# Where 34 one-hot lookups lie in a fused DLRM interaction and MLP kernel, who zeroes w1, and how many id slots there are

### Which function is being tuned?

```python
def reference(bottom, ids, tbl_0, ..., tbl_25, W1, b1, W2, b2, W3):   # 2048 samples, 26 features, rows of 128
    e = jnp.stack([tbl_f[ids[:, f]] for f in range(26)], axis=1)      # (2048, 26, 128)
    all_emb = jnp.concatenate([bottom[:, None, :], e], axis=1)        # (2048, 27, 128)
    gram = jnp.einsum('bfd,bgd->bfg', all_emb, all_emb)
    z = gram[:, TRIU_I, TRIU_J]                                       # 351 products of pairs
    h = jnp.concatenate([z, bottom], axis=1)                          # (2048, 479)
    h = jnp.maximum(h @ W1 + b1, 0.0)                                 # 512
    h = jnp.maximum(h @ W2 + b2, 0.0)                                 # 256
    return h @ W3
```

### Which lines change?

GpSimd no longer zeroes `w1`; VectorE does, after the row numbers. The broadcast ids have four slots instead of three. Feature 2 (`EXTRA`) is looked up from wide tile 1 on, not from 2 on, and feature 24 from wide tile 1 on, not from 0 on; where a feature isn't looked up it is gathered. The two look-ups of the first phase that stood with the first pair's first Gram halves stay there, and the following ones are drawn ahead by two places, so that they stand between the Gram halves of its second tile.

```diff
@@ -18,10 +18,10 @@
 
 SETS = ((12, 22, 19, 20, 2), (8, 17, 26, 24))
 LOOKED_UP = SETS[0] + SETS[1]
-
-EXTRA_FROM = 2
 EXTRA = len(SETS[0]) - 1
-GATHERED = [f for f in range(1, F) if f not in LOOKED_UP or f == LOOKED_UP[EXTRA]]
+
+FROM = {EXTRA: 1, len(LOOKED_UP) - 1: 1}
+GATHERED = [f for f in range(1, F) if f not in LOOKED_UP or LOOKED_UP.index(f) in FROM]
 ROW = {f: n for n, f in enumerate(GATHERED)}
 GROUP = 4
 PARTS = 2
@@ -39,16 +39,22 @@
     return runs
 
 
-GROUPS_WITH = evenly_spaced(GATHERED, GROUP)
-GROUPS_WITHOUT = evenly_spaced([f for f in GATHERED if f != LOOKED_UP[EXTRA]], GROUP)
-NG = len(GROUPS_WITH)
-assert len(GROUPS_WITHOUT) == NG
 NL = len(LOOKED_UP)
 
 
+def looked_up_in(q):
+    return [n for n in range(NL) if q >= FROM.get(n, 0)]
+
+
 def groups_of(i):
 
-    return GROUPS_WITH if i < 2 * EXTRA_FROM else GROUPS_WITHOUT
+    looked_up = [LOOKED_UP[n] for n in looked_up_in(i // 2)]
+    return evenly_spaced([f for f in GATHERED if f not in looked_up], GROUP)
+
+
+NG = len(groups_of(0))
+LAST_FROM = max(FROM.values())
+assert all(len(groups_of(2 * q)) == NG for q in range(LAST_FROM + 1))
 
 
 def gathers_until(i, g):
@@ -56,12 +62,8 @@
     return sum(len(groups_of(j)[g]) for j in range(i + 1))
 
 
-def looked_up_in(q):
-    return [n for n in range(NL) if n != EXTRA or q >= EXTRA_FROM]
-
-
-
-TABLE_ORDER = looked_up_in(0) + ([EXTRA] if EXTRA_FROM > 0 else [])
+
+TABLE_ORDER = looked_up_in(0) + sorted(FROM, key=lambda n: (FROM[n], n))
 FIRST = [0, len(SETS[0]), NL]
 SET_OF = [0] * len(SETS[0]) + [1] * len(SETS[1])
 
@@ -80,7 +82,7 @@
 PAIR = 2 * P
 WIDE = 2 * PAIR
 SLOTS = 4
-WIDE_SLOTS = 3
+WIDE_SLOTS = 4
 BUILT = 3
 RUNS = 3
 RUN = -(-WIDE // RUNS)
@@ -124,7 +126,7 @@
     SMALL_SLOTS = F * P // (VCHUNKS * P)
     LANDINGS = SMALL_SLOTS + 3
     EMBT_UNTIL = LANDINGS - 2
-    assert SMALL_SLOTS == 3 and EMBT_UNTIL >= NL0 - len(SETS[1]) and NL0 < NL <= 3 * SMALL_SLOTS
+    assert SMALL_SLOTS == 3 and EMBT_UNTIL >= len([n for n in looked_up_in(0) if n < len(SETS[0])]) and NL0 < NL <= 3 * SMALL_SLOTS
     assert VCHUNKS % 2 == 0
     PACKED = 16 * len(TRIPLES)
 
@@ -242,7 +244,7 @@
             return 2 * NUMBER[q, n] + half
 
 
-        BY_ACT = [3, 7, 11] + [h for q in range(1, NWIDE) for h in ([2 * NUMBER[q, EXTRA]] if q >= EXTRA_FROM else []) + [2 * NUMBER[q, NL - 1]]]
+        BY_ACT = [3, 7, 11] + [h for q in range(1, NWIDE) for h in ([2 * NUMBER[q, EXTRA]] if q >= FROM[EXTRA] else []) + [2 * NUMBER[q, NL - 1]]]
 
         def builds_by_dve(h):
 
@@ -250,7 +252,7 @@
 
         def first_turns(t):
 
-            return [(p, g) for p in range(2) for g in range(NG) if (1, NL0 - 4)[p] + g // 2 == t]
+            return [(p, g) for p in range(2) for g in range(NG) if (1, EMBT_UNTIL)[p] + g // 2 == t]
 
         block = ctx.enter_context(nc.Block())
 
@@ -348,7 +350,6 @@
 
             pool.iota(row_number_i[:], pattern=[[1, VCHUNKS]], base=0, channel_multiplier=VCHUNKS).then_inc(numbers_made, 1)
 
-            pool.memset(w1[:, 0:CHUNKS, :], 0.0).then_inc(w1_zero, 1)
 
 
             def gather(i, p, slot, groups, first=False):
@@ -368,7 +369,7 @@
                 gather(0, p, p, groups_of(0), True)
             for p in range(2):
                 gather(1, p, 2 + p, groups_of(1))
-            for first, end in ((1, EXTRA_FROM), (EXTRA_FROM, NPAIR_TILES // 2)):
+            for first, end in ((1, LAST_FROM), (LAST_FROM, NPAIR_TILES // 2)):
                 if first < end:
                     with pool.Fori(first, end) as d:
                         for e in range(2):
@@ -384,7 +385,7 @@
 
             def look_up(q, n, half, first=False):
                 number = NUMBER[q, n]
-                if half == 0 and (first or (q, n) == (EXTRA_FROM, EXTRA)):
+                if half == 0 and (first or q == FROM.get(n)):
                     pe.wait_ge(low_cast, TABLE_ORDER.index(n) + 1)
                 h = built(q, n, half)
                 if h in BY_ACT:
@@ -433,11 +434,12 @@
                     for h in range(HALVES):
                         grams(i - 1, 0, h, True)
                         look_up(q, *halves[h])
-                for m in range(max(len(halves), NG)):
+                ahead = HALVES if first else 0
+                for m in range(max(len(halves) - ahead, NG)):
                     if k == 0 and m < HALVES:
                         grams(i - 1, 1, m)
-                    if m < len(halves) and not (first and m < HALVES):
-                        look_up(q, *halves[m])
+                    if m + ahead < len(halves):
+                        look_up(q, *halves[m + ahead])
                     if k != 0 and m < HALVES:
                         grams(i - 1, 1, m)
                     if m < NG:
@@ -561,6 +563,7 @@
 
             dve.wait_ge(numbers_made, 1)
             dve.tensor_copy(row_number[:], row_number_i[:]).then_inc(numbers_ready, 1)
+            dve.memset(w1[:, 0:CHUNKS, :], 0.0).then_inc(w1_zero, 1)
             dve.wait_ge(numbers_ready, 1)
             for t, n in enumerate(looked_up_in(0)):
                 build_onehot(0, n, 0, True)
@@ -637,7 +640,7 @@
                     act.copy(staged[0][:, n, :], bank[:]).then_inc(looked_staged, 1)
                 else:
                     place = act.copy(embT[:, :, LOOKED_UP[n]], bank[:, 0:PAIR])
-                    if n == NL - 1:
+                    if n == max(looked_up_in(q)):
                         place.then_inc(lookup_placed, 1)
                     act.copy(staged[1][:, n - FIRST[1], :], bank[:, PAIR:WIDE]).then_inc(looked_staged, 1)
                 if number + WIDE_SLOTS < len(LOOKUPS):
@@ -646,7 +649,7 @@
             def place_lookups(q, b, k):
                 act.wait_ge(looked_staged, NUMBER[q, max(n for n in looked_up_in(q) if SET_OF[n] == k)] + 1)
                 for n, features in PLACES[k]:
-                    if n not in looked_up_in(q):
+                    if FIRST[k] + n not in looked_up_in(q):
                         continue
                     step = features[1] - features[0] if len(features) > 1 else 1
                     at = PAIR * b if k == 0 else 0
@@ -748,7 +751,7 @@
                                 if n == EARLY:
                                     place_lookups(ahead, 1, 1)
                                 stage_lookup(q, n)
-                                if n == EXTRA - 2 and q >= EXTRA_FROM:
+                                if n == EXTRA - 2 and q >= FROM[EXTRA]:
                                     build_onehot(built(q, EXTRA, 0))
 
             for h in range(HALVES):
```

### Where does the old version spend its time?

How to read it: one execution, slowest core, us unless ns; L and a number is a source line. 1 busy time by engine, 2 the same in 40 slices (tenths; PEclk the granted TensorE clock), 3 DMA queues, 4 the chain that set the end, 5 groups by cost and what they waited for, 6 DMA issues and landing times.

```text
span 379.8 us, 12565 instructions
## 1 busy us (share of the span) xinstructions
PE 326.6 (86%) x5388; PEld 259.1 (68%) x5388; DVE 222.1 (58%) x364; ACT 187.0 (49%) x321; POOL 271.5 (71%) x291
## 2 busy tenths in 40 slices
PE   0697597788999999798999999998999989849887
PEld 0475475566787778586886778686777778538676
DVE  4798699178484929199293938488384902121240
ACT  1488673264343854356333864375344854453322
POOL 7778777777777777777777777777777777777410
PEclk9999989969999999899999999999999999977999
DMA  6999836225322542334422542254422412322200
GB/s 167 249 205 241 212 93 153 77 70 154 81 76 67 132 114 66 80 85 125 113 69 75 128 110 68 77 123 100 101 74 69 104 52 69 78 73 57 57 24 5
DMA packets 32537, 38.66 MB, mean 102 GB/s; under 512 B 9790, under 2 KB 26387, under 8 KB 32481
## 3 DMA queue, kind: packets, MB, share of 16 engines
q0 software_dynamic: 9056, 18.42, 19.4%
q10 hardware_dynamic: 14148, 10.03, 11.6%
q1 hardware_dynamic: 9277, 9.39, 9.7%
HBM read 34.71 MB, written 0.01 MB: 91 GB/s over the span
## 4 chain that ended last, share of the span: by engine, by line
PE 47%; POOL 13%; DVE 11%; issue 9%; DMA 9%; ACT 7%; SPq 2%; ACTq 1%; POOLq 0%; DVEq 0%
PE looked_ps L399 15%; POOL rows L362 13%; PE mlp_ps L457 11%; PE gram_ps L425 10%; DVE onehot L540 9%; PE mlp_ps L485 6%; PE turned L411 5%; DMA ids_wide<-ids_looked 4%; DMA gram<-tbl 3%; ACT onehot L667 3%; PE mlp_ps L495 2%; SPq L330 2%; ACT onehot L670 2%; ACT gram L262 1%; DVE embT L272 1%
## 5 line engine op out<-in xcount | busy, mean ns | idle before, releaser
L362 POOL DMA_INDIRECT rows<-tbl,ids_now x280 | 267.8, 956 | 85.7 <-issue 82.6
L399 PE MATMUL looked_ps<-onehot,parts 125*128 125x512 f32 x544 | 147.3, 419 | 25.7 <-DVE parts L559 16.2
L540 DVE TENSOR_SCALAR onehot<-ids_wide,row_number 128x513 fp32r<-128x513 int32 x240 | 161.7, 737 | 10.0 <-DMA ids_wide<-ids_looked 9.5
L399 PEld LDWEIGHTS looked_ps<-onehot,parts 125*128 125x128 f32 x544 | 103.0, 198 | 53.3 <-issue 15.1
L272 DVE COPY embT<-turned 128x256 f32<-128x256 f32 (+2 forms) x84 | 48.6, 587 | 127.8 <-PE turned L411 127.8
L262 ACT COPY gram<-gram_ps 27x432 f32<-27x432 f32 x124 | 63.3, 510 | 66.9 <-PE gram_ps L425 57.5
L425 PE MATMUL gram_ps<-embT 128*27 128x27 f32 x4096 | 60.0, 196 | 18.1 <-issue 12.5
L425 PEld LDWEIGHTS gram_ps<-embT 128*27 128x27 f32 x4096 | 48.8, 107 | 35.2 <-issue 29.5
L411 PE MATMUL turned<-identity,rows 128*128 128x128 f32 x280 | 48.4, 284 | 7.0 <-DMA rows<-tbl,ids_now 6.3
L457 PE MATMUL mlp_ps<-z,w 126*128 126x256 f32 (+1 forms) x204 | 47.1, 369 | 0.0
L411 PEld LDWEIGHTS turned<-identity,rows 128*128 128x128 f32 x280 | 34.8, 143 | 17.6 <-DMA rows<-tbl,ids_now 8.3
(11 more groups left out here) (33 smaller groups left out, 80.7 us busy)
## 6 DMA issues: line engine op xcount, KB each, us to landing
ids_wide<-ids_looked ACTq DMA_DIRECT2D x32, 256.5 KB
rows<-tbl,ids_now POOLq DMA_INDIRECT x280
gram<-tbl SPq DMA_DIRECT2D x4, 448.0 KB
bottom<-bottomT SPq DMA_DIRECT2D x8, 128.0 KB
gram<-tbl ACTq DMA_DIRECT2D x2, 448.0 KB
embT<-tbl SPq DMA_DIRECT2D x2, 448.0 KB
z<-gram SPq DMA_DIRECT2D x16, 39.0 KB
z<-gram SPq DMA_DIRECT2D x15, 34.5 KB
```

Of the source, the lines that this page charges most:

```text
L362: pool.indirect_dma_start(rows[p][:, ROW[f], :], None, tables[f - 1], bass.IndirectOffsetOnAxis(ap=ids_now[:, slot, f - 1:f], axis=0),).th ...
L399: mm = pe.matmul(looked_ps[number % 2][:], parts[0:VROWS, n, part, HALF_CHUNKS * half + c, :], onehot[built(q, n, half) % BUILT][0:VROWS, ...
L540: ins = dve.tensor_scalar(onehot[h % BUILT][:, c, :], ids_wide[:, number % WIDE_SLOTS, :, 0:RUN], row_number[:, k:k + 1], None, ALU.is_equal)
```

### How fast was the old version?

| | before |
|---|---|
| median of the runs | 382.35 us |
| the profiled execution, and its span | 381.69 us, 379.8 us |
| PE busy, share | 326.6 us, 86% |
| POOL (GpSimd) busy, share | 271.5 us, 71% |
| DVE (VectorE) busy, share | 222.1 us, 58% |
| ACT (ScalarE) busy, share | 187.0 us, 49% |
| POOL gathers, L362, x280 | 267.8 us, mean 956 ns; 85.7 us idle just before them |
| PE lookups, L399, x544 | 147.3 us, mean 419 ns |
| chain that ended last, by engine | PE 47%, POOL 13%, DVE 11%, issue 9%, DMA 9%, ACT 7% |
| mean granted clock of TensorE | 0.969 |

### What was expected?

The prediction took GpSimd's queue of 280 gathers to bound the kernel, with only the zeroing of w1 on the path: 382.35 - 0.8 = about 381.5 us, between 379.9 and 382.9 us.

### Did it help?

Slower: a run takes 3.5% more time than it did.

The changed kernel takes 395.4 us (median of 6 runs, 392.56 to 395.89) against 382.15 us before (6 runs beside and ahead of it): a ratio of 1.0349, 95% interval 1.0311 to 1.0387. It is slower by 13.3 us, far outside the predicted range of 379.9 to 382.9 us. The profiled execution has a span of 393.9 us against 379.8. Ratios and their intervals leave out single slow runs, those more than 1.5% above the fastest of the same kernel.

What follows compares the result with a forecast made beforehand.

Steps and rivals of the forecast that it cites:

- The lookups between the Gram halves "shorten waits": First 100 us: these lookups and the fourth id slot shorten waits of VectorE and TensorE, none of it on the path.
- In the last stage TensorE is idle for 9.9 us anyway: Last stage before the tail: TensorE idles 73.0 - 63.07 = 9.9 us, taken as slack behind the gather queue.
- The strongest counter-case of the prediction: Second wide tile's ninth lookup puts TensorE behind by over 9.9 us; end about 386 us; slower by over 2%: 0.03.
- The gather queue: GpSimd's 280 gathers never stall and set the end; 24.4 us follow the last gather, unchanged by the diff.
- The zeros of w1: Ahead of the first gather: zeroing holds GpSimd 1.37 us; removing it saves 0.8 us, bounds 0 and 1.4.
- VectorE's memset: At the kernel's start: VectorE's zeroing may stretch the first gather a little; no size given.
- The ninth lookup and the fourth slot: First 100 us: about one lookup's time saved ahead of the first Grams, slot shortens waits; none on the path.

### Why was the prediction wrong?

**Main cause.** The kernel got slower because TensorE's lookups in the first look-up phase were moved two places ahead while VectorE went on building one-hots in its old order. (A feature's lookup is made in two halves of 8 matmuls, each with a one-hot of its own.) Four lookup halves then waited 3.2 to 3.4 us, and a fifth 1.36 us, for a one-hot that VectorE could only build after placing the group that TensorE had just turned. These waits came to 14.5 us, the phase from the first Gram to the first MLP took 56.4 us, and the first MLP started at 111.4 us instead of 97.4. With the old order on TensorE and everything else changed, the kernel took 380.09 us (ratio to before 0.9954, interval 0.9916 to 0.9992) and that phase 38.8 us; with the new order alone in the old kernel it took 396.92 us (ratio 1.037); and with the new order kept and VectorE's one-hots drawn ahead by two as well it took 381.28 us.

**The lookups between the Gram halves "shorten waits".** This is the first step that failed. The prediction said that the lookups drawn in between the Gram halves shorten TensorE's waits in the first 100 us; it took them for a filler of idle time and did not lay TensorE's new order beside the loop in VectorE's program that feeds it. That loop places group m, then builds the one-hot of half m + 3. Before, TensorE, having turned group m - 1, wanted half m, which VectorE builds in its round m - 3: two more rounds lay between. Afterwards it wanted half m + 2, which VectorE builds in the round of m - 1, behind the placement of the very group just turned. A lead of two rounds had become a lead of none. That can be read from the code, and the price of it from the 0.6 us of a placement and the 2.70 us of a one-hot. Instead of shorter waits the phase had 14.5 us of waits for one-hots, where the kernel before had 2.2 us. The Trainium skill, "TensorE: Matmul & The Clock Gate", section "Architectural detail: the array is 16× 32×32, not 1× 128×128", says that ScalarE and VectorE take their queues strictly in order; the trace agrees, since no one-hot passed the placement ahead of it.

**The clock makes the waits dearer.** Between 66 and 97 us the changed kernel's granted clock, the 0.71 in this line (window, length, busy time of PE, PEld, DVE, ACT and POOL, clock, DMA share, GB/s), is

```profile
66.00:97.00 31.00, 20.00 (x180) 15.01 (x181) 12.97 (x20) 13.24 (x19) 23.57 (x25) 0.71 0.34 91
```

against 0.87 between 71 and 97.4 us before. Five of its lookup halves take 3.5 to 3.8 us instead of 2.12 us, that is at the lower level, 1.2 GHz, for most of their time: 3.68 + 3.49 + 3 x 3.78 - 5 x 2.12 = 7.9 us. The first of the five, the one of 3.68 us, comes ahead of the long waits, behind Grams with pauses of 0.15 to 0.40 us, and the kernel before has one like it:

```profile
80.76 3.51 PE L399 MATMUL looked_ps<-onehot,parts 125*128 125x512 f32 x8
```

There the next half takes 2.12 us again. So the waits don't bring the clock down first; behind them it stays down. Against the same kernel with the old order (38.8 us long, 32.58 us of it busy) the phase grew by 17.6 us, of which 39.16 - 32.58 = 6.6 us is slower work and 11.0 us is more idling. That the clock stays down for the pauses is shown by filling them: with eight spare matmuls behind each turn the clock of the phase was 0.97, all halves but one (2.81 us) took 2.1 us again, and the phase was 5.7 us shorter although it held more work. The whole kernel was no faster for it (397.62 us), as the gain was lost in a later stage; why is open. The prediction had no term for this. The same page of the Trainium skill, section "HAM oscillation — how this bites in real kernels", tells of a matmul loop whose every round starts at the lower clock because TensorE waits for a DMA between short bursts. The trace agrees, here with waits for VectorE: in rounds of 8.0 us, of which a lookup half and a turn are some 4.8, the half takes 3.78 us each time.

**"In the last stage TensorE is idle for 9.9 us anyway".** This step failed too, and it made the loss reach the end. Only a third of those 9.9 us was time in which TensorE waited for gathers. The waits of PE in that window, 285 to 358 us before (us in total, times, longest), have

```profile
PE turned L411 <- DMA rows<-tbl,ids_now: 3.3, 3, 2.0
```

The rest was idle time inside TensorE's own chain (ahead of Grams, and for placements and a one-hot), which comes again however late TensorE is. The stages show it: from one MLP's end to the next, from the first one's on, TensorE took 39.1, 47.0, 39.0, 45.1 and 40.5 us before and 40.3, 48.0, 39.2, 45.4 and 40.6 us when it was 14 us late. Before, that is 42.1 us a pair tile on average, and 34 gathers at 1.25 us are 42.5 us: queue and TensorE were nearly tied. With 5.64 us of spare TensorE work ahead of the first MLP the old kernel took 386.03 us, 3.7 us more (2.1 to 5.2), so the slack was about 2 us. The strongest counter-case of the prediction, TensorE falling behind by more than its slack, had the direction right for the wrong reason: it blamed the ninth lookup, which with the old order cost nothing (382.29 us with the spread alone), and it gave 386 us where 395.4 us were measured, with a chance of 3% for slower by over 2%.

**The gather queue.** The prediction said that the queue never stalls and sets the end. The first half was right: 280 gathers, last start at 354.7 us instead of 355.4. The second held for the kernel before only by a little: there the chain that ended last lies on gathers from 289.2 to 355.4 us and reaches them from TensorE's turns. With TensorE 14 us late the queue no longer set the end; 39.2 us followed the last gather instead of 24.4.

**The zeros of w1.** The prediction took 0.8 us off the first gather's start, as GpSimd no longer zeroes w1 ahead of it. The term was mis-sized, for the gather waits for its ids too, and they come nearly as late. The start of the changed kernel:

```profile
2.04 1.34 DVE L566 MEMSET w<- 128x1536 f32 x1 [0.26 <-issue]
...
3.40 1.15 POOL L363 DMA_INDIRECT rows<-tbl,ids_now  x1 [1.83 <-DMA ids_now<-ids]
```

The first gather starts at 3.40 us instead of 3.52 us. Over all profiled runs it starts at 3.44 to 3.52 us with the zeros on GpSimd, and at 3.40 to 3.56 us with them on VectorE. The term is nothing that can be told from the spread of 0.1 us: at the lower bound given, not the 0.8 taken. Nor did VectorE's memset stretch the first gather, which takes 1.15 us in both. With TensorE's old order, the zeros on VectorE and the fourth slot together did bring about 2 us (380.09 us against 382.29 us, ten runs each); which of the two does, and how, is open.

**The ninth lookup and the fourth slot.** That one lookup fewer in the first wide tile brings the first Gram forward, and that this gives nothing in the end, was right: 4.0 to 6.4 us earlier, and a neutral 382.29 us with the spread alone. What the fourth slot does by itself was not measured.

### What carries over to other kernels?

When one engine's order is changed, write the order of the engine that feeds it beside it and count the lead at each step; if the consumer moves two places, the producer has to move two as well. An engine's idle time is slack only if it waits there for the queue that sets the end (here 3.3 us of 9.9); compare the stage lengths of the two chains (here 42.1 us against 42.5 us a pair) before calling either one free. And a short stall that repeats on TensorE should be priced with the lower clock behind it, not by its length alone.

### What was not expected of the hardware?

- With waits of 3.2 to 3.4 us between bursts TensorE's granted clock was 0.71 on average for 31 us and 0.76 over the phase, while the same phase with matmuls in the pauses had 0.97. More work in the phase made it 5.7 us shorter, though not the whole kernel faster (397.62 us against 395.4).
- The row-number conversion on VectorE, 128x8 elements, took 1.31 to 1.32 us in the four profiled runs in which GpSimd zeroed w1 beside it, and 0.17 us in the four in which it did not, as in the changed kernel:

```profile
1.60 0.17 DVE L565 CAST row_number<-row_number_i 128x8 f32<-128x8 int32 x1 [1.60 <-POOL row_number_i L351]
```

The zeroing itself took 1.37 us on GpSimd and 1.34 us on VectorE.
